# A pre-norm graph layer on one core: scatter tables built in group 0, first loads put in order of need, the square root issued later, and two of four output banks opened by a bias product instead of a copy

## The chip, the core and the metric

The kernel runs on one core of one Trainium2 chip. A core has a matrix engine (PE in the profile, TensorE), a vector engine (DVE, VectorE), an activation engine (ACT, ScalarE), a general engine (POOL, GpSimd) and a sequencer for transfers (SP, SyncE). Each runs its own instruction list strictly in order; they meet only at semaphores. Sixteen DMA engines move data between the chip's memory (HBM) and the on-chip memory. The metric is device microseconds (us) of one launch, the median of several runs; lower is better.

## The reference, cut to what matters

There are 100,000 nodes with 128 features and 25,000 edges sorted by destination, with 64 features each.

```python
def _L0_gnn_ref(x, edge_index, edge_attr, ...):
    row, col = (edge_index[0], edge_index[1])
    m_in = jnp.concatenate([x[row], edge_attr], axis=1)
    h = jax.nn.relu(m_in @ msg_w1 + msg_b1)
    messages = h @ msg_w2 + msg_b2
    aggregated = jax.ops.segment_sum(messages, col, num_segments=x.shape[0])
    u_in = jnp.concatenate([x, aggregated], axis=1)
    u = jax.nn.relu(u_in @ upd_w1 + upd_b1)
    updated_x = u @ upd_w2 + upd_b2
    return updated_x
edge_index = jnp.stack([src, dst])
h = jnp.maximum(_layernorm(x, axis=-1), 0.0)
x = x + _L0_gnn_ref(h, edge_index, edge_attr_64, ...)
```

Most nodes receive no edge. So every node gets the update with an aggregate of zero, and the rows of nodes that do receive edges are computed a second time with their aggregate and written over the first.

## The kernel before, in words

The work is cut into 49 groups. A group holds 2048 node rows (16 tiles of 128, in one of four buffers `xin`, by four "quarters" of 4 tiles) and 512 edges (4 tiles of gathered source rows `xs`, 4 of gathered destination rows `xd`). The engines run the groups one after another, each a fixed list written out by hand; the work of neighbouring groups overlaps.

- **POOL** gathers and scatters by lists of row numbers: per group 4 transfers into `xs`, 4 into `xd` (line 499) and 4 that write finished edge rows from `xd` to the output (line 504). In the turn of group g it gathers for group g + 2, waits until the edge rows of group g - 1 are ready (`v_oute`) and until that group's plain node rows are stored (`s_store`), and scatters group g - 1. The first two groups are gathered at the very start (line 403), with indices worked out from the first edges alone. The scatter also needs the tables `row_idx` and `out_idx`, made once for all groups.
- **SP** issues the plain transfers: the first edge numbers (`raw`), the keys (`dext`, `srow`), weights, node loads, edge attributes, masks, stores.
- **DVE** computes the layer norm statistics of the next group (24 `bn_stats`, line 687), their variance chain, the running sums over edges (the scan of line 875), normalizes 9 of 16 node tiles (line 757) and adds the products to the node rows (`add_out`, line 850).
- **ACT** takes the square root of the variances (`root`, line 588), normalizes 7 node tiles and the 8 edge tiles, and moves every first-layer product out of PSUM with relu (`evac_u`, line 616; `relu_scaled`, line 554).
- **PE** transposes tiles and runs the products. A quarter goes: transposes (line 940), `update` (line 949), `output` (four products onto one of two banks `bO[0]`, `bO[1]`, line 962). Four outputs per group use these two banks in turn.

The bias `c2` has to stand in an output bank before the products add to it. Three times per group DVE copies it there (`seed`, line 754), once ACT does (line 647). For the edge rows (`bE`) PE opens the bank with a product of a matrix of ones and the bias (`bias`, line 956); in group 0 it does so for `bO` too.

The tables come late: in group 0 DVE computes the last row of each destination (`end_rows`); in group 1 PE transposes it into `bE`, DVE turns it into tables (`scatter_tables`), and POOL, which reaches its wait for them in the turn of group 1, goes on.

Of the kernel before, what the change touches and what calls it, by code (L numbers as in the profile page):

```python
# [6 lines left out]
def bass_preln_gnn(  # L7
# [72 lines left out]
    with ctx:  # L80
# [179 lines left out]
        def _(sp):  # L260
# [11 lines left out]
            def load_src(v):  # L272
                sp.dma_start(srow[0:LAST, :], v[0:LAST * GE].rearrange("(g n) -> g n", n=GE)).then_inc(s_srow, 16)
                sp.dma_start(srow[LAST:G, :], v[EDGE_LAST:EDGES].rearrange("(g n) -> g n", n=GE)).then_inc(s_srow, 16)
# [4 lines left out]
            sp.wait_ge(s_fill, 2)  # L279
            load_keys(dst)  # L280
            load_src(src)
            sp.wait_ge(v_init, 2)
# [44 lines left out]
            load_attr(0, 0)  # L327
            load_x(GN, 1)
            load_attr(GE, 1)
            load_x(2 * GN, 2)  # L330

            sp.wait_ge(s_mrow, 1)
            sp.dma_start(mask_dram, mrow[:, :]).then_inc(s_mstore, 16)
            sp.wait_ge(s_mstore, 16)
            load_mask(0, 0)
            load_mask(1, 1)

            def keep_rows(g, s):
# [213 lines left out]
        def _(act):  # L552
# [23 lines left out]

            act.dma_start(xin[0][:, :, :], node_rows(x, 0)).then_inc(s_x[0], 16)
            act.wait_ge(s_zero, 1)
# [20 lines left out]
            for n in range(2):  # L599
                act.wait_ge(s_ends_ps, n + 1)  # L600
                nc.scalar.activation(in_idx[:, :, n, :].rearrange("p g c -> p c g"),
                                     bO[n][:, 0:C * G].rearrange("p (c g) -> p c g", c=C), ACT.Copy).then_inc(s_in_idx, 1)
            root(0, slice(0, T + C))
            act.wait_ge(s_v, 2)
# [14 lines left out]
            def group(i, k):  # L619
# [25 lines left out]
                if g > 0:  # L645
                    act.wait_ge(v_out, Q * g)
                    nc.scalar.activation(quad_of(bO[1]), c2_quad, ACT.Copy).then_inc(a_seed, 1)
                if more:
                    root(g + 2)
                norm_tiles(s, k % R, range(T - 1, T))  # L650
                evac_u(g, 2)
                act.wait_ge(p_hT, Q * g + 4)
# [19 lines left out]
        def _(dve):  # L672
# [112 lines left out]

            V_.tensor_tensor(out=mrow[:, :], in0=d_cur, in1=d_prev, op=ALU.is_equal).then_inc(s_mrow, 1)
            dve.wait_ge(s_firsts_ps, 1)
# [29 lines left out]

            def end_rows():

                V_.tensor_tensor(out=same_next, in0=d_cur, in1=d_next, op=ALU.is_equal).then_inc(s_idc, 1)  # L820
                V_.tensor_scalar(bound[:, :], gidx[:, :], float(GN), float(GN), ALU.mult, ALU.add).then_inc(s_idc, 1)
                V_.tensor_scalar(lastg[:, :], gidx[:, :], float(LAST), float(FAR), ALU.is_equal, ALU.mult).then_inc(s_idc, 1)
                dve.wait_ge(s_idc, 4)
                V_.tensor_scalar(bound[:, :], bound[:, :], float(NODE_LAST), lastg[:, 0:1], ALU.min, ALU.add).then_inc(s_idc, 1)
                dve.wait_ge(s_ends, 2)
                V_.scalar_tensor_tensor(out=wf, in0=same_next, scalar=float(FAR), in1=df,
                                        op0=ALU.mult, op1=ALU.add).then_inc(s_idf, 1)
                dve.wait_ge(s_idc, 5)
                V_.tensor_scalar(bad, df, bound[:, 0:1], None, ALU.is_ge).then_inc(s_idc, 1)
                dve.wait_ge(s_idc, 6)  # L830
                V_.reduce_sum(bad_sum[:, 1:2], bad, axis=AX.X).then_inc(s_bad, 1)

            def scatter_tables():
                dve.wait_ge(s_idx_ps, 1)
                V_.tensor_copy(out_idx[:, :, :].rearrange("p g c -> p c g"),
                               bE[:, 0:C * G].rearrange("p (c g) -> p c g", c=C)).then_inc(s_idx, 1)
                dve.wait_ge(s_late_ps, 1)
                V_.tensor_copy(flags[0:1, 1:2], late_ps[0:1, :]).then_inc(s_late_flag, 1)
                V_.tensor_scalar(skip[:, :], late_ps, 1.0, float(FAR), ALU.min, ALU.mult).then_inc(s_skip, 1)
                dve.wait_ge(s_skip, 1)  # L840
                V_.tensor_scalar(row_idx[:, :, :].rearrange("p g c -> p c g"),
                                 bE[:, 0:C * G].rearrange("p (c g) -> p c g", c=C), skip[:, 0:1], None, ALU.add).then_inc(s_idx, 1)

# [8 lines left out]
            def group(i, k):  # L852
# [13 lines left out]
                if more:  # L866
                    ln_variance(g + 2, 1 - s)
                seed(g, 2)

# [5 lines left out]
                V_.tensor_tensor_scan(run[s][:, :], mask[s][:, :], bM[:, :], run[1 - s][:, last_col:last_col + 1],  # L875
                                      ALU.mult, ALU.add).then_inc(v_run, 1)
                if more:
                    ln_inverse(g + 2)
# [12 lines left out]
                add_out(g, k % R, 1)  # L891
                seed(g, 3)
                if g == 0:
                    end_rows()
                if g == 1:
                    scatter_tables()
                if more:
# [8 lines left out]
                if more:  # L906
                    add_out(g, k % R, 3)
                    seed(g, 4)

# [6 lines left out]
        def _(pe):  # L916
# [61 lines left out]
            def group(i, k):  # L978
# [28 lines left out]
                if g == 0:  # L1007
                    bias(bO[0], g)
                    bias(bO[1], g)
                wait(pe, v_seed, 3 * g)  # L1010
                output(bO[0], uT[0], g > 0).then_inc(p_out, 1)
# [8 lines left out]
                update(g, 2, hT[0])  # L1020
                if g == 1:
                    pe.wait_ge(v_oute, 1)
                    pe.wait_ge(s_idf, 1)
                    index_columns(wf, bE).then_inc(s_idx_ps, 1)
                    pe.wait_ge(s_bad, 2)
                    mm(late_ps, ones[0:G, :], bad_sum[:, 1:2], start=True, stop=True).then_inc(s_late_ps, 1)
# [3 lines left out]
                output(bO[1], uT[1], g > 0).then_inc(p_out, 1)  # L1030
                pe.wait_ge(v_seed, 3 * g + 1)
                pe.wait_ge(a_u, Q * g + 3)
                update(g, 3, hT[1])
                output(bO[0], uT[2]).then_inc(p_out, 1)
                if more:
# [3 lines left out]
                def update_edges():  # L1039
                    wait(pe, v_oute, g)  # L1040
                    if g == 0:
                        pe.wait_ge(s_starts, 1)
                    if g == 1:
                        pe.wait_ge(s_idx, 2)
                        pe.wait_ge(s_late_flag, 1)
                    bias(bE, g)
                    pe.wait_ge(a_ue, g + 1)
                    output(bE, ueT, False).then_inc(p_oute, 1)

                if more:  # L1050
                    update_edges()
                pe.wait_ge(v_seed, 3 * g + 2)
                pe.wait_ge(a_u, Q * g + 4)
                output(bO[1], uT[3]).then_inc(p_out, 1)
                if not more:
# [28 lines left out]
```

## Time and profile before

| quantity | value |
|---|---|
| time, median of 3 runs | 802.09 us (801.16 to 802.75) |
| time of the profiled execution | 805.23 us |
| its span, first to last instruction | 803.4 us |
| busy PE / weight loads of PE / DVE / ACT / POOL | 93% / 68% / 91% / 83% / 72% |
| mean granted TensorE clock | 0.988 of full speed |

The span is read from one profiled execution; the time around it adds the launch and its end. Busy shares are means over the span. POOL's busy time leaves out the gap of some 0.3 us after each of its transfers, which the profile calls "issue".

### The profile page before, as it was taken

What the parts mean: (1) busy time and instruction counts of PE and PEld (TensorE: products, weight loads), DVE (VectorE), ACT (ScalarE), POOL (GpSimd) and SP (SyncE); (2) the same over time, 40 slices, a digit from 0 to 9 for tenths busy, and PEclk for the clock granted to TensorE, in tenths of its full rate; (3) what the DMA queues carried; (4) which work ended last, traced back from release to release, by engine and by line L of the source; (5) the groups of instructions that cost most, each with busy time, mean ns of one, the idle gap of its engine ahead of it and who ended that gap; (6) DMA issues with size and microseconds to landing.
All of it is one profiled execution on the core that took longest, in us unless ns stands there. A gap on an engine that the chain in (4) does not pass through costs nothing.

```text
span 803.4 us, 15333 instructions
## 1 busy us (share of the span) xinstructions
PE 745.4 (93%) x4193; PEld 548.1 (68%) x4242; DVE 733.7 (91%) x2687; ACT 665.3 (83%) x1480; POOL 574.6 (72%) x599
## 2 busy tenths in 40 slices
PE   1789999999999999999999999999999989999982
PEld 1467777777767767777766766777777667777662
DVE  4899999999989989999999999999999989999861
ACT  2678989989888978998988888898889879898871
POOL 5726777777777777777777777777777777777732
PEclk9999999999999999999999999999999999999997
DMA  7344666665666656666567666657657665766421
GB/s 233 122 164 163 228 207 213 240 228 193 235 236 196 220 205 232 193 246 235 190 235 242 196 218 225 228 193 251 226 191 247 234 195 212 247 217 204 173 98 57
DMA packets 75262, 166.01 MB, mean 207 GB/s; under 512 B 39404, under 2 KB 46852, under 8 KB 62764
## 3 DMA queue, kind: packets, MB, share of 16 engines
q1 hardware_dynamic: 54780, 127.48, 44.8%
q0 software_dynamic: 18816, 36.12, 15.3%
q10 hardware_dynamic: 1584, 1.44, 0.7%
q8 instruction: 35, 0.57, 0.3%
q14 instruction: 47, 0.39, 0.1%
HBM read 90.59 MB, written 76.86 MB: 208 GB/s over the span
## 4 chain that ended last, share of the span: by engine, by line
POOL 56%; issue 30%; PE 6%; DVE 3%; DMA 3%; POOLq 0%; ACT 0%; SPq 0%; DVEq 0%
POOL out_dram L504 21%; POOL xs L499 18%; POOL xd L499 16%; PE bO L962 2%; PE bP L949 1%; PE bT L940 1%; POOL xs L403 1%; DMA xd<-in_x_dram,first_idx 1%; DMA xd<-in_x_dram,in_idx 1%; POOL xd L403 1%; DMA run<-in_dst_dram 1%; DVE xin L850 0%; DVE y L757 0%; POOLq L504 0%; DVE st L687 0%
## 5 line engine op out<-in xcount | busy, mean ns | idle before, releaser
L504 POOL DMA_INDIRECT out_dram<-xd,row_idx x192 | 191.1, 995 | 86.2 <-issue 74.0
L499 POOL DMA_INDIRECT xs<-in_x_dram,in_idx x188 | 183.1, 974 | 57.3 <-issue 56.4
L499 POOL DMA_INDIRECT xd<-in_x_dram,in_idx x188 | 179.9, 957 | 58.9 <-issue 56.1
L962 PEld LDWEIGHTS bO<-U,uT 128*128 128x128 f32 x1568 | 196.1, 193 | 27.9 <-issue 27.4
L962 PE MATMUL bO<-U,uT 128*128 128x128 f32 x1568 | 210.7, 278 | 0.9
L949 PE MATMUL bP<-hT,U1a 128*128 128x512 f32 x392 | 206.4, 608 | 0.9
L559 ACT ACTIVATE y<-xin,shift,rstd 128x128 f32<-128x128 f32 x344 | 158.9, 491 | 0.0
L687 DVE BATCH_NORM_STATS2 st<-xin 128x6 f32<-128x128 f32 x784 | 155.8, 274 | 0.0
L616 ACT ACTIVATE uT<-bP,c 128x512 f32<-128x512 f32 x196 | 133.4, 681 | 23.3 <-PE bP L949 23.3
L940 PE MATMUL bT<-ident,y 128*128 128x128 f32 x784 | 121.3, 278 | 27.5 <-ACT y L559 16.5
L850 DVE TENSOR_TENSOR xin<-bO,xin 128x512 f32<-128x512 f32 x196 | 133.0, 679 | 9.3 <-PE bO L962 9.3
L757 DVE TENSOR_SCALAR y<-xin,mean,rstd 128x128 f32<-128x128 f32 x440 | 129.2, 356 | 5.9 <-DVE rstd L737 0.9
L940 PEld LDWEIGHTS bT<-ident,y 128*128 128x128 f32 x784 | 90.9, 142 | 60.3 <-ACT y L559 37.8
L554 ACT ACTIVATE hT<-bT 128x512 f32<-128x512 f32 x196 | 115.2, 588 | 7.8 <-PE bT L940 7.8
L572 ACT ACTIVATE ys<-xs,shift,rstd 128x128 f32<-128x128 f32 x196 | 80.8, 482 | 31.4 <-DVE shift L748 31.4
L949 PEld LDWEIGHTS bP<-hT,U1a 128*128 128x128 f32 x392 | 67.6, 193 | 53.7 <-issue 53.1
L754 DVE COPY bO<-c 128x512 f32<-128x512 f32 x146 | 101.1, 692 | 1.7
L572 ACT ACTIVATE yd<-xd,shift,rstd 128x128 f32<-128x128 f32 x196 | 85.5, 490 | 0.0
L687 DVE BATCH_NORM_STATS2 st<-xs 128x6 f32<-128x128 f32 x196 | 42.1, 276 | 25.1 <-DMA xd<-in_x_dram,in_idx 18.9
L875 DVE TENSOR_TENSOR_SCAN run<-mask,run,bM 128x512 f32<-128x512 bf16 x49 | 62.2, 1269 | 0.5 <-PE bM L1018 0.5
L962 PEld LDWEIGHTS bE<-U,ueT 128*128 128x128 f32 x392 | 51.5, 191 | 1.8
L1016 PE MATMUL bM<-zT,V 128*128 128x512 f32 x98 | 50.0, 592 | 2.6
(109 smaller groups left out, 886.0 us busy)
## 6 DMA issues: line engine op xcount, KB each, us to landing
xin<-in_x_dram SPq DMA_DIRECT2D x48, 1024.0 KB
out_dram<-xin SPq DMA_DIRECT2D x48, 1024.0 KB, 4.2
erow_dram<-xd SPq DMA_DIRECT2D x48, 256.0 KB
ea<-in_edge_attr_dram SPq DMA_DIRECT2D x49, 128.0 KB, 3.1
mask<-mask_dram SPq DMA_DIRECT2D x49, 128.0 KB, 3.3
out_dram<-xd,row_idx POOLq DMA_INDIRECT x192
xs<-in_x_dram,in_idx POOLq DMA_INDIRECT x188
xd<-in_x_dram,in_idx POOLq DMA_INDIRECT x188
```

The source lines that it names most:

```text
L499: pool.indirect_dma_start(t[:, c, :], None, x, bass.IndirectOffsetOnAxis(in_idx[:, g, n, c:c + 1], 0)).then_inc(s_src[g % R], 16)
L504: pool.indirect_dma_start(out, bass.IndirectOffsetOnAxis(table[:, g, c:c + 1], 0), xd[g % R][:, c, :], None, bounds_check=NODES - 1, oob_i ...
L554: return nc.scalar.activation(o, i, ACT.Relu, scale=SQD)
L559: last = nc.scalar.activation(y[s][:, j, :], xin[r][:, j, :], ACT.Identity, scale=rstd[s][:, j:j + 1], bias=shift[s][:, j:j + 1])
L572: last = nc.scalar.activation(tile[s][:, k, :], t[:, k, :], ACT.Identity, scale=rstd[s][:, T + j:T + j + 1], bias=shift[s][:, T + j:T + j ...
L616: nc.scalar.activation(uT[k][:, :, :].rearrange("d c p -> d (c p)"), bP[0][:, :], ACT.Relu, bias=c1[:, 0:1]).then_inc(a_u, 1)
L687: last = nc.vector.bn_stats(st[:, j, :], t[:, k, :])
L757: return V_.tensor_scalar(y[s][:, k, :], xin[r][:, k, :], mean[s][:, k:k + 1], rstd[s][:, k:k + 1], ALU.subtract, ALU.mult)
L850: V_.tensor_tensor(out=o, in0=bO[q % 2][:, :], in1=o, op=ALU.add).then_inc(v_out, 1)
L940: last = nc.tensor.transpose(bank[:, k * P:(k + 1) * P], t, ident[:, :])
L949: mm(bP[0][:, :], U1a[:, :], h[:, :], start=True, stop=True).then_inc(p_pre, 1)
L962: last = mm(bank[:, c * D:(c + 1) * D], u[:, c, :], U2[:, :], start=False, stop=c == 3, skip_group_check=seeded)
```

## The change

1. The tables move from group 1 to group 0. The rows of `end_rows` run before the group loop, with one comparison of a single column instead of a comparison of 512 columns and their sum. PE transposes them in group 0; DVE makes only the two small flags (`late_rows`, behind the scan); ACT makes `out_idx` and `row_idx`.
2. The first load of `xin[0]` goes from ACT's queue, where it was the very first, to SP's, behind the keys. The second and third node loads wait for the first gathered tiles. The mask row moves from DVE to ACT.
3. ACT issues `root` after its last node tile and `evac_u(g, 2)`, not before them.
4. DVE no longer copies the bias for quarters 2 and 3; PE opens both banks with a bias product as soon as the earlier sum has been added out. DVE's one remaining copy is for quarter 0, ACT's for quarter 1.

```diff
             sp.wait_ge(s_fill, 2)
             load_keys(dst)
+            load_x(0, 0)
             load_src(src)
...
             load_attr(0, 0)
-            load_x(GN, 1)
             load_attr(GE, 1)
-            load_x(2 * GN, 2)
-
             sp.wait_ge(s_mrow, 1)
             sp.dma_start(mask_dram, mrow[:, :]).then_inc(s_mstore, 16)
+            sp.wait_ge(s_xs0, C * 16)
+            load_x(GN, 1)
             sp.wait_ge(s_mstore, 16)
             load_mask(0, 0)
             load_mask(1, 1)
+            sp.wait_ge(s_src[0], landed(0))
+            load_x(2 * GN, 2)
...
-            act.dma_start(xin[0][:, :, :], node_rows(x, 0)).then_inc(s_x[0], 16)
...
+            act.wait_ge(s_firsts, 1)
+            nc.scalar.activation(mrow[:, :], first, ACT.Copy, scale=-1.0, bias=1.0).then_inc(s_mrow, 1)
             root(0, slice(0, T + C))
...
-                if more:
-                    root(g + 2)
                 norm_tiles(s, k % R, range(T - 1, T))
                 evac_u(g, 2)
+                if more:
+                    root(g + 2)
+                if g == 0:
+                    act.wait_ge(s_idx_ps, 1)
+                    act.wait_ge(s_skip, 1)
+                    act.wait_ge(s_late_flag, 1)
+                    nc.scalar.activation(out_idx[:, :, :].rearrange("p g c -> p c g"),
+                                         bE[:, 0:C * G].rearrange("p (c g) -> p c g", c=C), ACT.Copy).then_inc(s_idx, 1)
+                    nc.scalar.activation(row_idx[:, :, :].rearrange("p g c -> p c g"),
+                                         bE[:, 0:C * G].rearrange("p (c g) -> p c g", c=C), ACT.Identity,
+                                         bias=skip[:, 0:1]).then_inc(s_idx, 1)
                 act.wait_ge(p_hT, Q * g + 4)
...
-            V_.tensor_tensor(out=mrow[:, :], in0=d_cur, in1=d_prev, op=ALU.is_equal).then_inc(s_mrow, 1)
...
-                V_.tensor_scalar(bad, df, bound[:, 0:1], None, ALU.is_ge).then_inc(s_idc, 1)
-                dve.wait_ge(s_idc, 6)
-                V_.reduce_sum(bad_sum[:, 1:2], bad, axis=AX.X).then_inc(s_bad, 1)
...
+            V_.tensor_scalar(bad_sum[:, 1:2], d_cur[:, GE - 1:GE], bound[:, 0:1], None, ALU.is_ge).then_inc(s_bad, 1)
...
-                seed(g, 2)
...
+                if g == 0:
+                    late_rows()
...
-                seed(g, 3)
-                if g == 0:
-                    end_rows()
-                if g == 1:
-                    scatter_tables()
...
-                    seed(g, 4)
+                    seed(g + 1, 0)
...
-                if g == 1:
-                    pe.wait_ge(v_oute, 1)
+                if g == 0:
+                    pe.wait_ge(s_starts, 1)
                     pe.wait_ge(s_idf, 1)
...
-                pe.wait_ge(v_seed, 3 * g + 1)
+                pe.wait_ge(v_out, Q * g + 1)
+                bias(bO[0], g)
                 pe.wait_ge(a_u, Q * g + 3)
                 update(g, 3, hT[1])
-                output(bO[0], uT[2]).then_inc(p_out, 1)
+                output(bO[0], uT[2], False).then_inc(p_out, 1)
...
-                pe.wait_ge(v_seed, 3 * g + 2)
+                pe.wait_ge(v_out, Q * g + 2)
+                bias(bO[1], g)
                 pe.wait_ge(a_u, Q * g + 4)
-                output(bO[1], uT[3]).then_inc(p_out, 1)
+                output(bO[1], uT[3], False).then_inc(p_out, 1)
```

The order of PE in group 2, from the third `update` to the last output, first before and then after the change (`hT`, `uT`, `ueT` are the moved products, `y` the normalized tiles):

```order
L949 MATMUL bP0<-hT0,U1a 128x512
L940 MATMUL bT1<-ident,y0 128x128 x4
L962 MATMUL bO1<-U2,uT1 128x128 x4
L949 MATMUL bP0<-hT1,U1a 128x512
L962 MATMUL bO0<-U2,uT2 128x128 x4
L940 MATMUL bT0<-ident,y1 128x128 x4
L956 MATMUL bE<-bias_parts,ones_b 128x512
L962 MATMUL bE<-U2,ueT 128x128 x4
L962 MATMUL bO1<-U2,uT3 128x128 x4
```

```order
L947 MATMUL bP0<-hT0,U1a 128x512
L938 MATMUL bT1<-ident,y0 128x128 x4
L960 MATMUL bO1<-U2,uT1 128x128 x4
L954 MATMUL bO0<-bias_parts,ones_b 128x512
L947 MATMUL bP0<-hT1,U1a 128x512
L960 MATMUL bO0<-U2,uT2 128x128 x4
L938 MATMUL bT0<-ident,y1 128x128 x4
L954 MATMUL bE<-bias_parts,ones_b 128x512
L960 MATMUL bE<-U2,ueT 128x128 x4
L954 MATMUL bO1<-bias_parts,ones_b 128x512
L960 MATMUL bO1<-U2,uT3 128x128 x4
```

Two bias products have come in, one ahead of the fourth `update`, one ahead of the last output.

The order of ACT around the square root in group 1, before and after:

```order
L647 ACTIVATE bO1<-c2 128x512
L588 ACTIVATE st_root<-st_v 128x24
L559 ACTIVATE y1<-xin1,shift1,rstd1 128x128
L616 ACTIVATE uT2<-bP0,c1 128x512
L554 ACTIVATE hT1<-bT1 128x512
```

```order
L650 ACTIVATE bO1<-c2 128x512
L561 ACTIVATE y1<-xin1,shift1,rstd1 128x128
L619 ACTIVATE uT2<-bP0,c1 128x512
L589 ACTIVATE st_root<-st_v 128x24
L556 ACTIVATE hT1<-bT1 128x512
```

The root has moved behind the last node tile and the third moved product, directly ahead of the relu that makes `hT1` for the fourth `update`.

## Rows read from the trace of the kernel before

**Rows 1.** Page: the span, then busy us, share and instruction count by engine.
```profile
span 803.4 us, 15333 instructions
PE 745.4 (93%) x4193; PEld 548.1 (68%) x4242; DVE 733.7 (91%) x2687; ACT 665.3 (83%) x1480; POOL 574.6 (72%) x599
```
**Rows 2.** Page: the chain that ended last, shares of the span by engine.
```profile
POOL 56%; issue 30%; PE 6%; DVE 3%; DMA 3%; POOLq 0%; ACT 0%; SPq 0%; DVEq 0%
```
**Rows 3.** Timeline of POOL: start us, duration us, instruction [idle before <-releaser].
```profile
7.46 1.23 POOL L403 DMA_INDIRECT xs<-in_x_dram,first_idx  x1 [5.47 <-DVE first_idx L680]
...
46.71 0.94 POOL L499 DMA_INDIRECT xd<-in_x_dram,in_idx  x1 [0.30 <-issue]
63.83 1.02 POOL L504 DMA_INDIRECT out_dram<-xd,row_idx  x1 [16.18 <-issue]
...
756.92 1.02 POOL L504 DMA_INDIRECT out_dram<-xd,row_idx  x1 [0.30 <-issue]
```
**Rows 4.** Waits of the whole span: total us, times, longest us.
```profile
DVE st L687 <- DMA xd<-in_x_dram,in_idx: 18.9, 14, 3.4
```
**Rows 5.** Timeline of DVE, groups 24 to 25, and the last node add.
```profile
417.50 0.68 DVE L754 COPY bO<-c 128x512 f32<-128x512 f32 x1
...
425.76 0.28 DVE L724 RECIPROCAL st_r<-st_root 128x24 f32<-128x24 f32 x1
...
432.39 0.68 DVE L754 COPY bO<-c 128x512 f32<-128x512 f32 x1
...
787.31 0.69 DVE L850 TENSOR_TENSOR xin<-bO,xin 128x512 f32<-128x512 f32 x1 [0.42 <-PE bO L962]
```
**Rows 6.** Timeline of DVE in the start and group 0.
```profile
17.93 0.88 DVE L687 BATCH_NORM_STATS2 st<-xs 128x6 f32<-128x128 f32 x4 [5.37 <-DMA xs<-in_x_dram,first_idx]
...
34.23 0.87 DVE L687 BATCH_NORM_STATS2 st<-xs 128x6 f32<-128x128 f32 x4 [0.76 <-DMA xd<-in_x_dram,first_idx]
...
42.30 0.67 DVE L820 TENSOR_TENSOR flat<-flat 49x512 f32<-49x512 int32 x1
...
44.98 1.48 DVE L757 TENSOR_SCALAR y<-xin,mean,rstd 128x128 f32<-128x128 f32 x5
...
47.45 0.67 DVE L850 TENSOR_TENSOR xin<-bO,xin 128x512 f32<-128x512 f32 x1
```
**Rows 7.** Timeline of SP's queue: the load that waits for group 0's store.
```profile
52.02 0.34 SPq L262 DMA_DIRECT2D xin<-in_x_dram  x1
```
**Rows 8.** The first 8 us: the chain that ended last (start us, us, what).
```profile
1.34 4.33 DMA run<-in_dst_dram
```
**Rows 9.** Windows: us, busy of PE, PEld, DVE, ACT, POOL, PEclk, DMA share, GB/s.
```profile
2.00:4.50 2.50, 0.00 (x0) 0.00 (x0) 0.00 (x0) 0.00 (x0) 0.00 (x0) 1.00 0.84 321
```
**Rows 10.** The tile xs in the first 60 us: its gathers from issue to landing.
```profile
DMA to landing us min/median/max: 2.6/4.6/6.3
```
**Rows 11.** Timeline of PE in group 25 (a matmul of fp32 leaves two records).
```profile
424.27 1.02 PE L949 MATMUL bP<-hT,U1a 128*128 128x512 f32 x2
...
425.57 1.06 PE L962 MATMUL bO<-U,uT 128*128 128x128 f32 x8
426.65 1.10 PE L949 MATMUL bP<-hT,U1a 128*128 128x512 f32 x2
...
428.91 0.38 PE L956 MATMUL bE<-bias_parts,ones_b 128*128 128x512 bf16 x1
429.13 1.05 PE L962 MATMUL bE<-U,ueT 128*128 128x128 f32 x8
```
**Rows 12.** Timeline of ACT over the same stretch.
```profile
424.10 0.22 ACT L588 ACTIVATE st_root<-st_v 128x24 f32<-128x24 f32 x1 [0.21 <-DVE st_v L718]
424.23 0.48 ACT L559 ACTIVATE y<-xin,shift,rstd 128x128 f32<-128x128 f32 x1
425.33 0.69 ACT L616 ACTIVATE uT<-bP,c 128x512 f32<-128x512 f32 x1 [0.63 <-PE bP L949]
425.92 0.59 ACT L554 ACTIVATE hT<-bT 128x512 f32<-128x512 f32 x1
```

More of the change, by code:

```diff
@@ L647, in group @@
                     nc.scalar.activation(quad_of(bO[1]), c2_quad, ACT.Copy).then_inc(a_seed, 1)
+                norm_tiles(s, k % R, range(T - 1, T))
+                evac_u(g, 2)
                 if more:
                     root(g + 2)
-                norm_tiles(s, k % R, range(T - 1, T))
-                evac_u(g, 2)
+                if g == 0:
[7 more added lines that the diff above has]
+                                         bias=skip[:, 0:1]).then_inc(s_idx, 1)
                 act.wait_ge(p_hT, Q * g + 4)
@@ L816, in _ @@
             V_.tensor_copy(bias_parts[64:65, :], c2_rest2[64:65, :]).then_inc(s_c2, 1)
[L818 to L828, printed above, removed]
-                V_.tensor_scalar(bad, df, bound[:, 0:1], None, ALU.is_ge).then_inc(s_idc, 1)
-                dve.wait_ge(s_idc, 6)
-                V_.reduce_sum(bad_sum[:, 1:2], bad, axis=AX.X).then_inc(s_bad, 1)
@@ L833, in scatter_tables @@
[L833 to L836, printed above, removed]
+            V_.tensor_tensor(out=same_next, in0=d_cur, in1=d_next, op=ALU.is_equal).then_inc(s_idc, 1)
+            V_.tensor_scalar(bound[:, :], gidx[:, :], float(GN), float(GN), ALU.mult, ALU.add).then_inc(s_idc, 1)
+            V_.tensor_scalar(lastg[:, :], gidx[:, :], float(LAST), float(FAR), ALU.is_equal, ALU.mult).then_inc(s_idc, 1)
@@ new lines, in _ @@
+            dve.wait_ge(s_idc, 4)
+            V_.tensor_scalar(bound[:, :], bound[:, :], float(NODE_LAST), lastg[:, 0:1], ALU.min, ALU.add).then_inc(s_idc, 1)
+            dve.wait_ge(s_ends, 2)
+            V_.scalar_tensor_tensor(out=wf, in0=same_next, scalar=float(FAR), in1=df,
+                                    op0=ALU.mult, op1=ALU.add).then_inc(s_idf, 1)
+            dve.wait_ge(s_idc, 5)
+            V_.tensor_scalar(bad_sum[:, 1:2], d_cur[:, GE - 1:GE], bound[:, 0:1], None, ALU.is_ge).then_inc(s_bad, 1)
@@ L837, in scatter_tables, with late_rows @@
+            def late_rows():
                 dve.wait_ge(s_late_ps, 1)
+                V_.tensor_scalar(skip[:, :], late_ps, 1.0, float(FAR), ALU.min, ALU.mult).then_inc(s_skip, 1)
                 V_.tensor_copy(flags[0:1, 1:2], late_ps[0:1, :]).then_inc(s_late_flag, 1)
[L839 to L842, printed above, removed]
@@ L1009, in group @@
                     bias(bO[1], g)
-                wait(pe, v_seed, 3 * g)
+                wait(pe, v_seed, g)
                 output(bO[0], uT[0], g > 0).then_inc(p_out, 1)
@@ L1041, in update_edges @@
                     if g == 0:
-                        pe.wait_ge(s_starts, 1)
-                    if g == 1:
                         pe.wait_ge(s_idx, 2)
```

## The prediction

> **What bounds the kernel now.** I read the page first. PE and DVE are busy over 90% of the span, POOL 72% [rows 1], which points at PE or DVE. The chain that ended last says otherwise: POOL and the "issue" gaps of 0.3 us between its transfers hold 86% of it [rows 2]. So I read POOL's timeline next. Its 32 opening gathers run back to back from 7.46 us and end at 46.71 + 0.94 = 47.65. Then POOL stands for 16.18 us and starts its first scatter at 63.83 [rows 3]. From there to the scatter of group 45 at 756.92 it has no such hole: (756.92 - 63.83) / 45 = **15.40 us per group**.
>
> What can the other engines do in that time? A stretch in which DVE is not held by a gather gives it: from one copy behind a group's last add to the next, 432.39 - 417.50 = **14.89 us** [rows 5]. That is shorter than 15.40, so DVE runs ahead until it meets a gather that has not landed; the waits show 14 such stops, 18.9 us in all [rows 4]. The kernel before is therefore POOL's pace from 63.83 on, plus a tail: 803.4 - 63.83 = 739.6 us.
>
> **The late start.** The first scatter needs three things: the edge rows of group 0, the stored node rows of group 0, and the tables. The last node add of group 0 starts at 47.45 [rows 6], and SP's load that waits for the store goes out at 52.02 [rows 7], so the store had landed 4.57 us after that add began. Only the tables, which DVE makes in group 1, keep POOL until 63.83. With tables in group 0 the wait is worth 63.83 - 52.02 = 11.8 us even if nothing else moves.
>
> **First loads.** The chain of the first 8 us is one small transfer, the first destination numbers: 4.33 us from 1.34, landed at 5.67 [rows 8]. Over 2.0 to 4.5 us the DMA engines are 84% busy at 321 GB/s [rows 9]: that is the node load of 1 MB which ACT issued first. A gather of 64 KB needs 2.6 us at least and 4.6 in the median to land [rows 10]; put at 2.6, the numbers land at 3.94, 1.7 us earlier; at 4.6 nothing is gained. I take 1.7, since the 1 MB is then behind them. POOL's first gather moves from 7.46 to 5.76 and its 32 gathers end at 45.95. The Trainium skill (DMA: Bandwidth & Descriptors, Issuing engines are not separate DMA queues) says that SP, ACT and POOL queues share the 16 engines and interleave, so that a load moved to another queue gains no bandwidth, only order; by that rule the source keys now stand behind the node load, against this change. The trace agrees as far as rows 8 and 9 go.
>
> The four gathers of `xs[0]`, at 1.24 us each (0.94 and the gap [rows 3]), have the last one issued 4.0 us after the first starts; with 2.6 to 4.6 us to land that gives 12.4 to 14.4 us, not 17.93, at which DVE goes on after 5.37 us of idling [rows 6]. The two loads that compete with them now are held back. I take 13.4. From there to the gathered tiles of group 1 DVE took 34.23 - 17.93 = 16.30 us, of which 0.76 idle [rows 6]. The mask row leaves (about 0.6, a 512-column operation as at 42.30), and the end rows come in: they took 44.98 - 42.30 = 2.68 us [rows 6], and lose two 512-column operations for one tiny one, so about 1.7. That makes 13.4 + 15.5 - 0.6 + 1.7 = 30.0. The same gathers landed at 34.23 before; 1.7 us earlier is 32.5 if two node loads in a row slow them as one did, and 28.4 by 2.6 us behind POOL's sixteenth gather. I take 30.8 for this point.
>
> From it to the last add of group 0 it was 47.45 - 34.23 = 13.22 us. Two copies of 0.68 spaced 0.6 leave (1.2) and the end rows leave (2.68); the flags cost 0.2, and I give 1.0 for DVE waiting on PE, since ACT now makes two tables of 196 columns ahead of the relu for the fourth `update`. Behind ACT's wait for the flags stand that relu, `ueT` and the edge tiles, so PE's fourth `update` is late with it. The sum is 30.8 + 10.5 = **41.3** (39.5 to 44.7). The store lands 4.6 later, at 45.9. POOL is free at 45.95 plus a gap: the first scatter starts at about **46.4**, 17.4 us earlier. If POOL's pace stays the bound, the span is 46.4 + 739.6 = **786.0**.
>
> **The steady groups.** DVE loses two copies, 1.2 us of 14.89. PE gains two bias products. One costs 429.13 - 428.91 = 0.22 us of PE, read at the same product for `bE` [rows 11]; two are 0.43. The fourth `update` now starts 426.65 - 424.27 = 2.38 us after the third, though PE's own work between them is 1.30 + 0.89 = 2.19 [rows 11]: PE waits there for `hT1`, which ACT makes right behind `uT2` at 425.92 [rows 12]. The root goes in ahead of that relu and costs its spacing of 0.13 (424.10 to 424.23 [rows 12]). So the fourth `update` comes after 2.38 + 0.13 = 2.51, and the first bias product fits into the wait: 2.19 + 0.22 = 2.41. The second one has no cover. The new compute pace is 14.89 + 0.13 + 0.22 = **15.24**, PE's instead of DVE's; 15.02 if ACT's relu was never the limit, 14.89 + 0.43 + 0.13 = 15.45 if nothing hides.
>
> So the change pays for the start with a slower pace of compute, still under POOL's 15.40. But compute now starts only 5 us ahead of POOL instead of 16, and catches up slowly. Its own end is 41.3 + 47 x 15.24 + 13.7 for the last group (about 1.5 less, without next-group transposes and with the edge product behind it) + 803.4 - 787.31 = 16.1 of tail [rows 1, 5]: **787.4**. The two limits, 786.0 and 787.4, lie so close that neither covers the other's hiccups; I take 787.5 for the span. The profiled execution took 805.23 us around a span of 803.4, and the runs' median is 802.09, 1.3 below the span. So the median of after is 787.5 - 1.3 = **786**.
>
> The root's other effect: in groups where DVE is late, ACT no longer holds the last node tile for it. That removes a stall which POOL's lateness caused and I count it at nothing; its cover is POOL's own pace, and where that is gone PE would wait the more for `hT1`, which stands behind the root.
>
> **Rivals.**
> - *Both bias products and the root are paid in full* (pace 15.45): 41.3 + 47 x 15.45 + 13.9 + 16.1 = 797.5, a time of 796. For it: DVE had no idle time in its 14.89 us, so PE's small waits there may be mere consequence. Against it: the 0.19 us at the fourth `update`.
> - *The gathers set the start.* The point I put at 30.8 stays at 34.2, because second and third node load now run together against the gathers. Then 44.7 + 47 x 15.24 + 13.7 + 16.1 = 790.8: 789.5.
> - *PE hides more and the numbers land sooner*: pace 15.02, first scatter at 44.0. POOL's limit gives 783.6, compute 41.3 + 47 x 15.02 + 29.8 = 777; so 782.
> - *Slower: the late root closes a loop.* The reciprocal started 425.76 - 424.27 = 1.49 us after the third `update`; now the root can start only behind `uT2`, at 1.65, and frees DVE at about 1.92. Reciprocal, shift, edge tiles, `uT3` and the last output hang on it in a row. They come 0.43 later while PE itself comes 0.56 later at that output (0.13 + 2 x 0.22), so it just fits. It decides from a pace of (803.4 - 71.1) / 47 = 15.58 on, that is, if the row needs 0.45 us more than I reckon; with 0.7 more, 15.8: 813.7, a time of 812.
> - *The tables don't release POOL*: some other wait (the store, a kept copy) holds the first scatter at 62. Then 801.6, a time of 800. Rows 7 speak against it.
> - *DVE is the bound after all*, as its occupancy suggests: a pace of 14.89 - 1.2 = 13.7 with POOL no limit gives 41.3 + 47 x 13.7 + 29.8 = 715. POOL's unbroken run [rows 3] excludes it, all but 1 in 100. The Trainium skill (Perfetto Trace Analysis, Identifying the Most-Contended Engine) would look there first, as it names the engine of highest occupancy; here the trace disagrees, because POOL's gaps are not counted as busy.
>
> **How the numbers follow.** Chances: the forecast 0.53 (its own range 781 to 792), full price 0.13, gathers 0.10, more hidden 0.11, slower 0.07, tables 0.05, DVE 0.01. The range runs from the good case with a few us to spare, 778, to the full price, 797, and leaves out about 0.15. A measurement of this kernel can tell about 0.2%, 1.6 us, from no change. Faster by more: the first four and the last, and half of "tables", 0.89; within it 0.03, slower 0.08.
>
> **What would show it.** POOL's first scatter at 45 to 48 us with little idle before it; the first destination numbers landing before 4.5; DVE at the gathered tiles of group 1 near 31; a gap from last add to last add of 15.1 to 15.3 us in most groups, PE with hardly any idle time; fewer DVE waits for gathers until late in the span; about 98 more bias products on PE of 0.22 us spacing. The forecast is wrong if that pace is over 15.45, if POOL waits for stores in the steady groups, or if the first scatter starts after 50.

## The result: 794.7 us, half of the gain that was forecast

| | before | after |
|---|---|---|
| median of the runs | 802.42 us (801.16 to 803.00, 4 runs) | 794.67 us (794.57 to 795.87, 4 runs) |
| profiled execution, and its span | 805.23 and 803.4 | 794.61 and 792.8 |

The ratio of after to before is 0.9906, with a 95% interval of [0.9891, 0.9922]: 7.75 us faster where 16 were forecast. The time lies in the range of 778 to 797.

The page of after, its span, two of its busy rows and its chain, beside [rows 1, 2]:

```profile
span 792.8 us, 15433 instructions
PE 760.4 (96%) x4340; PEld 551.9 (70%) x4340; DVE 679.9 (86%) x2585; ACT 662.5 (84%) x1483; POOL 572.1 (72%) x599
...
PE 94%; DVE 2%; ACT 1%; DMA 1%; issue 1%; POOL 0%; ACTq 0%; POOLq 0%; DVEq 0%
```

POOL, 56% of the chain before, is gone from it. The start was nearly as forecast. First POOL's timeline (beside [rows 3]): first gather, last opening gather, first scatter and the scatter of group 45; then DVE's (beside [rows 6]): the destination numbers, the gathered tiles of groups 0 and 1, and the last three adds of group 0.

```profile
4.70 1.36 POOL L405 DMA_INDIRECT xs<-in_x_dram,first_idx  x1 [2.71 <-DVE first_idx L692]
...
43.92 0.94 POOL L501 DMA_INDIRECT xd<-in_x_dram,in_idx  x1 [0.30 <-issue]
48.58 1.02 POOL L506 DMA_INDIRECT out_dram<-xd,row_idx  x1 [3.72 <-DMA out_dram<-xin]
...
740.30 1.02 POOL L506 DMA_INDIRECT out_dram<-xd,row_idx  x1 [0.30 <-issue]
```

```profile
2.91 0.21 DVE L690 CAST run<-run 16x128 f32<-16x128 int32 x1 [0.95 <-DMA run<-in_dst_dram]
...
12.58 0.86 DVE L699 BATCH_NORM_STATS2 st<-xs 128x6 f32<-128x128 f32 x4
...
30.62 0.85 DVE L699 BATCH_NORM_STATS2 st<-xs 128x6 f32<-128x128 f32 x4
...
39.58 0.69 DVE L852 TENSOR_TENSOR xin<-bO,xin 128x512 f32<-128x512 f32 x1 [0.75 <-PE bO L960]
41.57 0.69 DVE L903 TENSOR_TENSOR xd<-bE,xd 128x512 f32<-128x512 f32 x1 [1.30 <-PE bE L960]
42.67 0.69 DVE L852 TENSOR_TENSOR xin<-bO,xin 128x512 f32<-128x512 f32 x1 [0.41 <-PE bO L960]
```

The gathers no longer hold DVE at 12.58 or 30.62; the adds at the end of group 0 wait for PE, 2.46 us in the three rows. From 42.67 on the groups follow at 15.32 us in most (15.29 to 15.48; the shorter last one 13.6). The waits of DVE over the whole span show what is new: a wait for ACT's root, twice at the start and then 0.41 us in every group from group 1 on (the kernel before has two, both at the start), and no wait for a gather of `xd` in the groups (14 in [rows 4]).

```profile
DVE xin L852 <- PE bO L960: 33.6, 53, 5.1
DVE run L876 <- PE bM L1016: 24.5, 48, 1.2
DVE st_r L736 <- ACT st_root L589: 22.4, 49, 1.8
```

### The profile page after: what moved, and what is told of

The parts are those of the page before. It is cut to its first block, busy times and chain, and to the rows that moved or that the text cites. A ratio compares the mean times of both kernels' runs of the same rounds, so it can differ in the third digit from the quotient of the medians.

```text
span 792.8 us, 15433 instructions
## 1 busy us (share of the span) xinstructions
PE 760.4 (96%) x4340; PEld 551.9 (70%) x4340; DVE 679.9 (86%) x2585; ACT 662.5 (84%) x1483; POOL 572.1 (72%) x599
## 4 chain that ended last, share of the span: by engine, by line
PE 94%; DVE 2%; ACT 1%; DMA 1%; issue 1%; POOL 0%; ACTq 0%; POOLq 0%; DVEq 0%
PE bO L960 22%; PE bP L947 22%; PE bT L938 17%; PE bE L960 5%; PE bP L997 5%; PE bM L1016 5%; PE bP L1000 5%; PE bM L1014 5%; PE bO L954 3%; PE bM L938 1%; PE bE L954 1%; PE bM L1012 1%; DMA b<-in_L_gnn_msg_b_dram 1%; DVE st L699 1%; POOL out_dram L506 0%
## 5 line engine op out<-in xcount | busy, mean ns | idle before, releaser
L501 POOL DMA_INDIRECT xd<-in_x_dram,in_idx x188 | 177.6, 945 | 57.3 <-issue 52.4
L960 PE MATMUL bE<-U,ueT 128*128 128x128 f32 x392 | 51.7, 275 | 0.0
L997 PE MATMUL bP<-eaT,W1b 128*128 128x256 f32 x196 | 50.4, 380 | 0.0
L1016 PE MATMUL bM<-hdT,U1a 128*128 128x512 f32 x98 | 50.0, 592 | 0.0
```

What stands on the lines that cost most here:

```text
L501: pool.indirect_dma_start(t[:, c, :], None, x, bass.IndirectOffsetOnAxis(in_idx[:, g, n, c:c + 1], 0)).then_inc(s_src[g % R], 16)
L960: last = mm(bank[:, c * D:(c + 1) * D], u[:, c, :], U2[:, :], start=False, stop=c == 3, skip_group_check=seeded)
```

## The experiments

In each batch the kernel before ran again on the same chip: medians 803.73 (11 runs), 802.91 (17) and 802.72 (17), single runs from 799.2 to 808.2. Ratios are to these. After itself was not run again in them, so differences from its 794.67 cross batches.

**before_again** is the kernel before, profiled a second time, for the step from span to time.

> The kernel before, unchanged, profiled a second time. Theory A (the profiled execution on which the prediction was built was some 3 us slower than the usual one: its time was 805.23 us against a median of 802.4): a span near 800.6 us, a time near 802.4, that is 1.8 us above the span as in the changed kernel, and no stretch of low TensorE clock in the middle of the span. Rival B (the two kernels differ in the time outside the span): a span near 803.4 again with a time near 802.4.

801.79 us around a span of 799.9: Theory A. Time minus span is 1.9 us here, 1.8 to 2.0 in the runs of after, and 1.8 in the execution on which the prediction rests (805.23 around 803.4). That execution was about 3 us slower than the median, and "1.3 below the span" came from setting its span beside the median.

**root_back** puts the root back to where it was; the rest of the change stays.

```diff
+                if more:
+                    root(g + 2)
                 norm_tiles(s, k % R, range(T - 1, T))
                 evac_u(g, 2)
-                if more:
-                    root(g + 2)
```

> The changed kernel with the square root put back ahead of the last node tile and the third moved product. Theory A (in the new, PE-bound groups the late root takes time from PE twice: it delays hT1 by 0.12 us, and it makes DVE wait 0.41 us for the reciprocal, so that the next group's first normalized quarter reaches PE at the last moment): the fourth update starts 2.40 us after the third instead of 2.49, DVE's waits for the root vanish (22 us in all before), the pace falls from 15.32 to 15.15 to 15.22, the time to 787 to 790 us. Rival B (the 0.08 us by which the pace exceeds the forecast are weight loads and nothing of the root): pace 15.30 or more, time within 1 us of 794.7.

783.93 us (783.10 to 785.95), ratio 0.9759 [0.9729, 0.9788]: 10.7 us below after, more than Theory A had it. The last add of group 0 stays (42.47); every group takes 15.09 instead of 15.32, and 47 x 0.23 is 10.8. Moving one instruction of 0.2 us costs more than the whole change had gained.

The timelines of one group show how. After: PE's third `update`, its transposes of the next group's third quarter, and the next third `update`; then ACT's evacuation, root, edge tiles `ys` and the relu of the next group's second quarter, which frees the bank that those transposes need; then DVE's reciprocal and shift. One fence is one engine.

```profile
403.52 1.02 PE L947 MATMUL bP<-hT,U1a 128*128 128x512 f32 x2
...
412.53 0.63 PE L938 MATMUL bT<-ident,y 128*128 128x128 f32 x4
...
418.84 1.02 PE L947 MATMUL bP<-hT,U1a 128*128 128x512 f32 x2
```

```profile
404.58 0.69 ACT L619 ACTIVATE uT<-bP,c 128x512 f32<-128x512 f32 x1 [1.10 <-PE bP L947]
405.16 0.21 ACT L589 ACTIVATE st_root<-st_v 128x24 f32<-128x24 f32 x1
...
407.27 1.65 ACT L574 ACTIVATE ys<-xs,shift,rstd 128x128 f32<-128x128 f32 x4 [0.80 <-DVE shift L760]
...
411.80 0.58 ACT L556 ACTIVATE hT<-bT 128x512 f32<-128x512 f32 x1
```

```profile
405.41 0.30 DVE L736 RECIPROCAL st_r<-st_root 128x24 f32<-128x24 f32 x1 [0.41 <-ACT st_root L589]
...
407.06 0.17 DVE L760 SCALAR_TENSOR_TENSOR shift<-mean,rstd 128x24 f32<-128x24 f32 x1
```

The starts make a closed ring: update to evacuation 1.06, to the root 0.58, to the reciprocal 0.25, to the shift 1.65, to `ys` 0.21, from there ACT without one pause to the relu 4.53, to the transposes 0.73, and PE from there to the next third `update` 6.31. The sum is 15.32, the pace. The starts of any such round add up to the pace; what makes it a ring that holds the kernel is that no step has slack. The step to show that is from the relu to PE: the transposes start 0.15 us after the relu's end, and 0.13 to 0.15 after it in each of 41 groups between 60 and 700 us. The same places with the root back, PE, ACT and then DVE:

```profile
412.59 1.02 PE L947 MATMUL bP<-hT,U1a 128*128 128x512 f32 x2
...
421.39 0.60 PE L938 MATMUL bT<-ident,y 128*128 128x128 f32 x4
...
427.67 1.02 PE L947 MATMUL bP<-hT,U1a 128*128 128x512 f32 x2
```

```profile
412.38 0.22 ACT L589 ACTIVATE st_root<-st_v 128x24 f32<-128x24 f32 x1 [0.18 <-DVE st_v L730]
...
415.82 1.65 ACT L574 ACTIVATE ys<-xs,shift,rstd 128x128 f32<-128x128 f32 x4 [0.40 <-DVE shift L760]
...
420.35 0.58 ACT L556 ACTIVATE hT<-bT 128x512 f32<-128x512 f32 x1
...
421.59 0.60 ACT L556 ACTIVATE hsT<-bT 128x512 f32<-128x512 f32 x1 [0.40 <-PE bT L938]
```

```profile
413.99 0.28 DVE L736 RECIPROCAL st_r<-st_root 128x24 f32<-128x24 f32 x1
```

The root now runs before the update ends, `ys` starts 3.23 instead of 3.75 after it, and the relu again 4.53 later; but the transposes start 0.46 after the relu's end, and ACT waits for PE at `hsT`: the ring has slack, and PE sets the pace.

**seeds_back** keeps the late root and gives the copies of two banks back to DVE.

```diff
+                seed(g, 2)
...
+                seed(g, 3)
...
-                pe.wait_ge(v_out, Q * g + 1)
-                bias(bO[0], g)
+                pe.wait_ge(v_seed, 3 * g + 1)
...
-                output(bO[0], uT[2], False).then_inc(p_out, 1)
+                output(bO[0], uT[2]).then_inc(p_out, 1)
```

> The changed kernel with DVE's copies for quarters 2 and 3 put back and the two bias products of PE taken out; tables, loads and the late root stay. Theory A (the two bias products made PE the bound and used up half of what the early start brought): pace of compute near 14.9 to 15.0 wherever no gather holds it, so POOL's pace binds again from its first scatter at 47 to 49 us on; span 784 to 787, time 786 to 789. Rival B (the bias products pay, because DVE was the bound): slower than 794.7, near 798.

796.60 us (795.74 to 797.51), ratio 0.9908 [0.9879, 0.9937]. Theory A fails, and rival B's reason with it: the pace is 15.33 here too. So after's pace is not that of PE's two products: with them or without, the ring holds it. DVE's reciprocal waits for the root here as well:

```profile
407.01 0.30 DVE L736 RECIPROCAL st_r<-st_root 128x24 f32<-128x24 f32 x1 [0.32 <-ACT st_root L589]
```

**tables_behind_relu** moves ACT's two tables of group 0 behind the relu for the fourth `update`.

```diff
-                if g == 0:
-                    act.wait_ge(s_idx_ps, 1)
...
                 act.wait_ge(p_hT, Q * g + 4)
                 relu_scaled(hT[1][:, :], bT[1][:, :]).then_inc(a_hT, 1)
+                if g == 0:
+                    act.wait_ge(s_idx_ps, 1)
...
```

> The changed kernel with ACT's two tables of group 0 behind the relu that makes hT1 instead of ahead of it. Theory A (the wait of 2.64 us that PE has in group 0 comes from these tables, and PE then shows the low clock level for some 4 us): PE idles 1.3 us less there, no slow matmuls behind it, the last add of group 0 starts 1.5 to 2.5 us earlier than 42.67, the time falls by 1 to 2.5 us to 792.2 to 793.7; the pace of 15.32 stays. Rival B (something else holds PE there, or the start is hidden by POOL): 794.7 within 0.5 us.

792.41 us (792.10 to 792.84), ratio 0.9857 [0.9828, 0.9885]; last add of group 0 at 40.34, pace 15.33. The 2.3 us of theory A came, but best2 and after_busy, below, show that most of them are not the tables' own time.

**start_only** is the first two parts alone: the edits of root_back and seeds_back together.

> The change's first two parts alone (tables in group 0, loads by need); the root stands ahead of the last node tile again and DVE copies the bias into all seeded banks, as before. Theory A (the early start is all of the gain, the products pay nothing): compute can go at 14.9 us per group as in [rows 5], POOL at 15.3 to 15.4 holds it; the first scatter starts near 49.6, as with the copies back, so the span is 49.6 + 45 x 15.35 + 43 = 783 and the time about 785, within 0.5% of the 783.9 of the kernel with the root back; DVE waits for gathers again, 10 or more stops. Theory B (with the root early the products are needed for compute to follow): the pace of last adds is above 15.4 and the time above 790.

788.80 us (785.36 to 792.22), ratio 0.9824 [0.9786, 0.9862]. The first scatter (47.15) came sooner than theory A had it and the pace where no gather holds DVE is 14.9, yet its time did not come, and the sentence that the products pay nothing fell: with products and an early root the time is 784 (root_back, and root_mid in this batch). DVE's timeline late in the span, where compute has caught up with POOL, shows the stops:

```profile
668.67 0.87 DVE L699 BATCH_NORM_STATS2 st<-xs 128x6 f32<-128x128 f32 x4 [0.80 <-DMA xd<-in_x_dram,in_idx]
701.58 0.87 DVE L699 BATCH_NORM_STATS2 st<-xs 128x6 f32<-128x128 f32 x4 [3.04 <-DMA xd<-in_x_dram,in_idx]
```

From the last add of group 39 to that of 45 five of six groups took 15.5 to 18.4 us instead of 14.9. That compute which never meets POOL is worth more than a faster one that does fits this; which part of the 4.4 us is POOL's pace and which the stops was not separated.

**bias_only** is the kernel before with the fourth part alone (the edit of seeds_back, turned round).

> The kernel before with the fourth part alone: two of the four output banks are opened by products. Theory A: POOL's scatters from about 64 us on hold everything, and a compute pace of 15.09 is still under POOL's 15.3 to 15.4, so the time stays within 0.4% of that of before; DVE's waits for gathers shrink, because compute runs into them less. Theory B (the products lie on the path that ends last): 0.2 us per group more, about 10 us, a time of 811 or more. Theory C (DVE's copies were on that path): 790 or less.

799.02 us (796.28 to 800.42, 12 runs), ratio 0.9950 [0.9928, 0.9972]: 0.5% faster, just past the 0.4% of theory A. DVE's waits for gathers did not shrink as theory A had it: 28 stops, 35.9 us, against 15 and 16.5 in before_again. POOL's first scatter tells why the time still fell, in bias_only and in before_again:

```profile
61.02 1.02 POOL L504 DMA_INDIRECT out_dram<-xd,row_idx  x1 [12.55 <-issue]
```

```profile
64.64 1.02 POOL L504 DMA_INDIRECT out_dram<-xd,row_idx  x1 [15.80 <-issue]
```

With fewer copies DVE comes to the tables in group 1 sooner, and POOL starts 3.6 us earlier (2.8 beside the first profile of before, [rows 3]); the medians differ by 3.9. From there to the scatter of group 45 POOL takes 15.4 us per group in both ((754.80 - 61.02) / 45 and (756.84 - 64.64) / 45), so the steady products change nothing there.

**best2** joins the edits of root_back and tables_behind_relu.

> The changed kernel with the root ahead of the last node tile again and with ACT's two tables behind the relu for the fourth update of group 0. Theory A (the two faults are separate and add up): last add of group 0 near 40.2, first scatter near 46.0, 15.09 us per group, so the span is 781.2 - 2.2 = 779 by compute and 46.0 + 45 x 15.33 + 43 = 779 by POOL; a time of 780 to 782. Theory B (POOL's pace takes the gain of the start back): the first scatter does not move from 48.1, and the time stays at 783 to 785.

782.74 us (781.72 to 783.67), ratio 0.9747 [0.9714, 0.9780]. Neither theory: the pace is 15.09, but the last add of group 0 comes at 42.43, not 40.2. ACT's timeline of group 0 shows why:

```profile
33.90 0.22 ACT L589 ACTIVATE st_root<-st_v 128x24 f32<-128x24 f32 x1 [4.81 <-DVE st_v L730]
34.03 0.48 ACT L561 ACTIVATE y<-xin,shift,rstd 128x128 f32<-128x128 f32 x1
```

With the root early, ACT stands at it for DVE's late variance and holds the last node tile, which PE needs next: PE idles 2.87 us, and its granted clock is 0.50 (the lower of its two levels, 1.2 GHz) from 36 to 39 us. root_back has the same wait (4.17 us) and the same last add with the tables ahead of the relu.

**root_mid** puts the root between the last node tile and the evacuation.

```diff
                 norm_tiles(s, k % R, range(T - 1, T))
-                evac_u(g, 2)
                 if more:
                     root(g + 2)
+                evac_u(g, 2)
```

> The changed kernel with the root one place earlier, between the last node tile and the third evacuation into uT. Theory A (the late root costs because it can only start behind that evacuation, which waits for the third update, so that reciprocal, shift and edge tiles come late in a row): the root then runs before the third update ends, the reciprocal follows at 1.4 us after it began without a wait for ACT, and the pace is 15.09 to 15.12, a time of 783 to 786. Theory B (the root costs by its own 0.13 us ahead of the relu, or by the node tile that it lets go first): the pace stays above 15.2 and the time above 789.

784.40 us (782.62 to 785.06), ratio 0.9769 [0.9735, 0.9802], 15.09 in every group. Theory A: neither the root's own time nor the node tile costs, only the place behind an evacuation that waits for the third `update`.

**after_busy** fills PE's idle time in group 0.

```diff
+                if isinstance(g, int) and g == 0:
+                    for _ in range(12):
+                        mm(bO[0][:, :].rearrange("p (a d) -> p a d", a=4), ones_b[:, 0:P],
+                           c2_parts.rearrange("n (a d) -> n a d", a=1).to_broadcast([P, 4, D]), start=True, stop=True)
                 bias(bO[0], g)
                 pe.wait_ge(a_u, Q * g + 3)
```

> The changed kernel with 12 extra bias products in group 0, ahead of the fourth update, where PE stood idle for 2.64 us; each writes the bias into the bank that the bias product opens anyway, so the result is not changed. Theory A (the idle time is followed by a lower granted clock, 0.50 from 37 to 40 us, and that is most of what tables behind the relu saved): PE's clock stays at 1.00 in 36 to 41 us, the fourth update takes 1.1 instead of 1.49 us, the last add of group 0 comes near 41 instead of 42.67, and the time is 792.4 to 793.3. Theory B (ACT's tables ahead of the relu cost by themselves): the last add stays near 42.6 and the time at 794.2 to 795.2.

792.96 us (792.59 to 793.13), ratio 0.9868 [0.9834, 0.9902]; last add of group 0 at 40.90 instead of 42.67. Theory A. The windows (us, busy of PE, PEld, DVE, ACT, POOL, PEclk, DMA share, GB/s) of after and then of after_busy:

```profile
34.00:36.00 2.00, 0.00 (x0) 0.00 (x0) 1.86 (x9) 1.11 (x3) 1.70 (x2) 1.00 0.24 77
...
37.00:40.00 3.00, 3.00 (x14) 2.49 (x13) 2.25 (x7) 2.66 (x7) 2.25 (x3) 0.50 0.42 106
...
400.00:433.00 33.00, 33.00 (x192) 24.06 (x191) 29.15 (x113) 29.10 (x66) 25.08 (x27) 1.00 0.66 221
```

```profile
34.00:36.00 2.00, 2.00 (x11) 0.84 (x9) 1.86 (x10) 1.24 (x4) 1.63 (x2) 1.00 0.29 81
...
37.00:40.00 3.00, 3.00 (x25) 2.77 (x24) 2.51 (x8) 3.00 (x9) 2.13 (x3) 1.00 0.37 95
```

PE stands idle at 34 to 36 us in after, then works at 0.50; with the filler it works on at 1.00 and does 25 instead of 14 instructions in the next 3 us. Twelve products that compute nothing new gain 1.7 us.

**best3** keeps the root late in group 0 alone, and the tables behind the relu.

```diff
+                if more and not (isinstance(g, int) and g == 0):
+                    root(g + 2)
                 norm_tiles(s, k % R, range(T - 1, T))
                 evac_u(g, 2)
-                if more:
+                if more and isinstance(g, int) and g == 0:
                     root(g + 2)
...
```

> The changed kernel with the root late in group 0 alone, early in all others, and with ACT's two tables behind the relu for the fourth update. Theory A (with the root early in group 0, ACT holds the last node tile for DVE's late variance and PE idles over 2 us there; with the root late there it does not): PE's clock stays at 1.00 in 30 to 41 us, the last add of group 0 comes at 40.3, the pace is 15.09, the span 779, the time 780.5 to 781.5. Theory B (the clock falls in group 0 whatever the order): last add near 42.4, a time of 782.5 to 783.5.

780.99 us (780.70 to 781.95), ratio 0.9717 [0.9689, 0.9746], the lowest median of all. Theory A in the start: last add of group 0 at 40.23, first scatter at 45.98, PE's clock 1.00 throughout 28 to 44 us. The spans are 778.8 to 779.3 in four runs, as expected, and 780.1 in the slowest, which was the profiled one: late in it DVE stops four times, 4.2 us, for gathers of `xd`, and two groups take 0.5 and 0.7 us more, so POOL is close behind as the next bound.

**tables_only** is the first part alone, but for the mask row, which stays on ACT.

> The first part alone: tables in group 0, with the node loads issued as before, the root early and the copies on DVE. Beside the kernel with the first two parts (788.8, first scatter 47.2). Theory A (the loads' order sets when group 0 starts): the first destination numbers land at 5.7 instead of 2.9, the tiles of group 0 are read at 17 to 18 instead of 12.6, the first scatter starts near 50 to 51 and the time is 791 to 793. Theory B (the start hangs on DVE's work, which has room after the gathers): the first scatter starts by 48 and the time is 788 to 790.

793.61 us (791.10 to 796.20), ratio 0.9864 [0.9833, 0.9895]; beside start_only, the order of the loads is worth 4.8 us by the medians, of two batches (the intervals overlap). DVE and POOL show both ends of it, the tiles of group 0 and the first scatter:

```profile
19.13 0.87 DVE L697 BATCH_NORM_STATS2 st<-xs 128x6 f32<-128x128 f32 x4 [5.74 <-DMA xs<-in_x_dram,first_idx]
```

```profile
54.71 1.02 POOL L503 DMA_INDIRECT out_dram<-xd,row_idx  x1 [6.05 <-DMA out_dram<-xin]
```

The scatter is later than theory A's 50 to 51; this profiled execution was the slowest of its five, and its granted clock was 0.50 from 41 to 47 us.

**late_only** is the kernel before with the third part alone.

> The kernel before with the third part alone, the root behind the third evacuation into uT. Theory A (the late root holds compute at 15.32 us per group, and POOL at 15.3 to 15.4 covers it): compute ends at 48.4 + 17.3 + 46 x 15.32 + 12.9 + 16.1 = 799, the span of before is 799.9, so the time is within 0.4% of before, with fewer or no waits of DVE for gathers. Theory B (the two limits add up, since neither covers the other's stops): over 0.5% slower, 807 or more.

801.36 us (800.37 to 802.99, 12 runs), ratio 0.9980 [0.9962, 0.9998]. Theory A: the pace is 15.32 to 15.33 in most groups from the fifth on, as in after, and behind POOL it costs nothing. DVE's waits in it:

```profile
DVE st_r L724 <- ACT st_root L588: 14.9, 48, 0.8
```

## Why the prediction was half right

**What held.** The chain moved from POOL to PE and compute; the destination numbers landed at 2.9 (forecast 3.94), POOL's first scatter 15 us earlier than before (17.4 forecast). The products' term was right too: 14.89 + 0.22 is 15.11, and with the root early the pace is 15.09. The root's direct price held as well: the fourth `update` comes 2.49 after the third (forecast 2.51), and 2.40 with the root early. The point put at 30.8 came at 30.62, partly by luck: group 0's tiles were read 0.8 earlier than reckoned (12.58), and DVE then took 18.0 us instead of 16.6.

**The step that failed** is the sentence on the late root, "so it just fits". I followed the row of work behind the root to the last output only, where PE would come 0.56 later as well. The row goes on: through ACT's unbroken 4.53 us of tiles and evacuations to the relu of the next group's second quarter, through PE's transposes that need its bank, and back into the next third `update`. `ys` starts 0.52 later than with the root early; 0.31 of that was slack ahead of those transposes, and the rest comes back each group with 0.03 more on PE behind them, 0.24 by these rows, where the paces differ by 0.23. I had priced the root at 0.13 in the forecast, where it measured 0.23 (15.32 against 15.09), and put the ring among the rivals, with 7 in 100 and the price 0.7. It is that rival's mechanism at a smaller size: by its own account (0.45 more gives 15.58) the row needed 0.19 us more than I reckoned, not 0.7. Three kernels tell it apart from PE's products: root_back and root_mid remove it with the products in, seeds_back has it without them.

**The sizes.** The span was 5.3 above the forecast 787.5: 47 x (15.32 - 15.24) = 3.8 by the pace, 42.67 - 41.3 = 1.4 by the start. Of the start, "1.0 for DVE waiting on PE" measured 2.46: PE's wait at the fourth `update` had been foreseen, the lower clock behind it not (1.8 us by after_busy). The last 3.1 us are span to time, forecast as -1.3 and measured as +1.8. (The prediction's chances of being faster add up to 0.905 where it says 0.89; nothing hangs on it.)

**What each part is worth.** Tables in group 0, 9 us (tables_only); the loads' order, 4.8 more (start_only); the products, 4.4 more once the root is early (root_mid); the late root, minus 10.7 (after beside root_back). The first three together reach 784, near the 786 forecast for all four.

## What to carry to other kernels

Price a moved instruction by the whole ring that it stands in: follow what waits for it, through every engine's queue, until the ring comes back to the instruction that releases it, and look at each step for slack; if no step has any, every 0.1 us is paid in every group. A window in which PE is busy 33.00 of 33.00 us and a chain of which it holds 94% did not show it, as PE's waits were pieces of under 0.1 us; the wait of another engine that is new in every group (DVE for the root, 0.4 us) did. And take the step from span to time from several runs, not from the one that was profiled.

## What the runs showed of the hardware

- After 2.64 us of idle time of PE its granted clock fell to 0.50 for about 3.4 us (after), and filler products kept it at 1.00 (after_busy). Idle times of 2.13, 2.79, 2.87 and 3.43 us were followed by the same (root_back, root_mid, best2, seeds_back), and 3.00 us with 1.00 soon behind it by about 7 us at 0.50 (tables_only); one of 2.69 was not (start_only, 1.00 throughout): idle time alone does not tell it.
- Kernels that POOL or DVE's stops hold scatter most: 799.2 to 808.2 us (before) and 785.4 to 792.2 (start_only), against 792.1 to 792.8 (tables_behind_relu) and 794.6 to 795.9 (after), which the ring holds. Those that PE holds with POOL close behind lie between: 783.1 to 786.0 (root_back) and 782.6 to 785.1 (root_mid). Why they scatter was not tested.
